# Sorting samples to experts in a mixture-of-experts block: an eight-largest operation, another order of loads and engine programs, and common code for the last stores

## The edit

The samples of the first block of each expert are no longer placed by a one-hot product on TensorE. Row e of a small tile holds the row numbers of the samples of expert e and zeros elsewhere, and one VectorE `max` gives the eight largest of each of the 8 partitions. Input rows now have the padding ahead of the samples. The table for later blocks is made after the first quarter of block 0 on TensorE. The first `w_in` is loaded by SyncE's queue instead of ScalarE's. The residual rows are loaded by SyncE, one plain DMA of 64 KB for each sample, and the indirect loads of GpSimd are gone. SyncE's loads stand in another order, `w_in` and the columns three blocks ahead. The warm-up is 8 and 7 matmuls instead of 5, 4 and 3. The raw product of block 0 takes two samples at a time (8 matmuls of 128 columns instead of 4 of 256). Within an iteration ScalarE and VectorE take their tasks in another order, and the last block is written to a tile of its own and stored by code behind the branches.

```diff
-    WARM_UP = (5, 4, 3)
+    WARM_UP = (8, 7)
...
         def samples(eng, t):
-            at = QUAD * t
+            at = QUAD * (t - E)
             return nc.values_load_multi_w_load_instructions(
-                table[0:1, at:at + QUAD], engines=[eng.engine], min_val=0, max_val=ROWS - 1,
+                first_rows[t:t + 1, 0:QUAD] if t < E else table[0:1, at:at + QUAD], engines=[eng.engine], min_val=0, max_val=ROWS - 1,
                 skip_runtime_bounds_check_because="the sort places rows 0 to ROWS - 1")[1]
...
-                                  xT_loaded[t % XT_RING], 16)
-        def rows_of(t, tile):
-            return bass.IndirectOffsetOnAxis(ap=row_of[:, 2 * t + tile:2 * t + tile + 1], axis=0)
-        def load_x(pool, t):
+                                  first_x_loaded[j % 2] if t == 0 else xT_loaded[t % XT_RING], 16)
+        def load_x(eng, t):
             if t >= X_RING:
-                pool.wait_ge(stored[t % X_RING], 4 * loads_of(t - X_RING, X_RING))
-            for tile in range(2):
-                pool.indirect_dma_start(xs[:, t % X_RING, tile, :], None, xr.rearrange("o s h -> (o s) h"),
-                                        rows_of(t, tile)).then_inc(x_loaded[t % X_RING], 16)
-        def store(eng, t, slots):
+                eng.wait_ge(stored[t % X_RING], 4 * loads_of(t - X_RING, X_RING))
+            rows = samples(eng, t)
+            for j in range(QUAD):
+                eng.dma_start(slot(t, j), xr[bass.ds(rows[j], 1), :, :].rearrange("o s h -> (o s) h")).then_inc(
+                    x_loaded[t % X_RING], 16)
+        def store(eng, t, slots, done=None):
...
+                    stored[t % X_RING] if done is None else done, 16)
+        def last_rows(eng):
+            end = eng.value_load(table[0:1, T_LAST:T_LAST + 1], min_val=QUAD, max_val=LATER)
+            return nc.values_load_multi_w_load_instructions(
+                table[0:1, bass.ds(end - QUAD, QUAD)], engines=[eng.engine], min_val=0, max_val=ROWS - 1,
+                skip_runtime_bounds_check_because="the sort places rows 0 to ROWS - 1")[1]
+        def store_last(eng, rows, slots):
+            for j in slots:
+                eng.wait_ge(last_y_ready, j // 2 + 1)
+                eng.dma_start(out[bass.ds(rows[j], 1), :, :].rearrange("o s h -> (o s) h"),
+                              last_y[(j % 2) * S:(j % 2 + 1) * S, j // 2, :]).then_inc(last_stored, 16)
...
         def _(sp):
-            sp.wait_ge(idx_loaded, 16)
+            load_first_wi(sp, 0)
             sp.dma_start(first_bias[:, :, :], par[0:2, :, 3 * H:3 * H + IC].rearrange("e p c -> p e c")).then_inc(first_bias_loaded, 16)
             sp.wait_ge(samples_ready, 1)
             load_xT(sp, 0, (0, 1))
                              max_dma_last_dim=PIECE).then_inc(first_wo_loaded[i], 16)
             load_first_wi(sp, 1)
             load_xT(sp, 1)
+            load_wi(sp, 2, 2)
+            load_xT(sp, 2)
+            load_wo(sp, 1, 1)
             load_params(sp, 0, 0)
-            load_wi(sp, 2, 2)
-            load_wo(sp, 1, 1)
-            load_xT(sp, 2)
+            load_x(sp, 0)
             load_params(sp, 1, 1)
             load_wo(sp, 2, 2)
+            load_x(sp, 1)
+            load_wi(sp, 3, 3)
             load_params(sp, 2, 2)
-            def iteration(t, ahead):
-                if ahead:
-                    e = expert(sp, t + 2)
-                    load_wi(sp, t + 2, e)
-                    load_xT(sp, t + 2)
-                    load_params(sp, t + 2, e)
+            load_xT(sp, 3)
+            load_x(sp, 2)
+            def iteration(t, blocks):
+                if t + 3 < blocks:
+                    load_wi(sp, t + 3, expert(sp, t + 3))
+                    load_xT(sp, t + 3)
+                if t + 2 < blocks:
+                    load_wo(sp, t + 2, expert(sp, t + 2))
                 if t >= 2:
                     store(sp, t - 2, (2, 3))
...
-                if t >= 1:
-                    store(sp, t - 1, (0, 1))
-                if ahead:
-                    load_wo(sp, t + 2, e)
+                if t + 2 < blocks:
+                    load_params(sp, t + 2, expert(sp, t + 2))
+                    load_x(sp, t + 2)
+                store(sp, t - 1, (0, 1))
             def end(t):
-                iteration(t - 2, False)
-                iteration(t - 1, False)
-                store(sp, t - 2, (2, 3))
-                store(sp, t - 1, (0, 1, 2))
+                iteration(t - 3, t)
+                iteration(t - 2, t)
+                iteration(t - 1, t)
+                store(sp, t - 2, (2, 3), last_stored)
                 for i in range(X_RING):
-                    sp.wait_ge(stored[i], 4 * 16 * len(range(i, t, X_RING)))
+                    sp.wait_ge(stored[i], 4 * 16 * len(range(i, t - 1, X_RING)) - (32 if i == (t - 2) % X_RING else 0))
             sp.wait_ge(table_ready, 1)
             n = entry(sp, T_BLOCKS, MAX_BLOCKS, E)
-            for t in range(1, MIN_BLOCKS - 2):
-                iteration(t, True)
-            from_block(sp, n, MIN_BLOCKS, lambda t, _: iteration(t - 2, True), end)
+            for t in range(1, MIN_BLOCKS - 3):
+                iteration(t, MIN_BLOCKS)
+            from_block(sp, n, MIN_BLOCKS, lambda t, _: iteration(t - 3, t + 1), end)
+            rows = last_rows(sp)
+            store_last(sp, rows, (0, 1, 2))
+            sp.wait_ge(last_stored, 6 * 16)
...
-            iota(expert_iota[:, :, :], [[1, E], [0, QUAD]], 0)
-            iota(sample_less[:, :], [[-1, SLOTS]], -B, 1)
-            iota(place_iota[:, :, :], [[0, E], [1, QUAD]], 0)
-            iota(table_base[:, 0:SLOTS], [[1, SLOTS]], B)
+            iota(which_expert[:, :], [[0, 1]], 0, 1)
+            iota(sample_row[:, :], [[1, B]], SLOTS)
+            iota(candidates[:, B:B + QUAD], [[1, QUAD]], 0, QUAD)
+            pool.wait_ge(fills_done, 2)
+            nc.gpsimd.affine_select(out=behind[:, :], in_=ones[:, 0:B], compare_op=ALU.is_gt, fill=0.0, base=0,
+                                    pattern=[[1, B]], channel_multiplier=-1).then_inc(const_step, 1)
             iota(fours[:, :], [[QUAD, MAX_BLOCKS - E]], QUAD)
             iota(slot_iota[:, :], [[1, LATER]], FIRST)
-            pool.wait_ge(const_step, 7)
-            for half in range(2):
-                iota(row_base[half * S:(half + 1) * S, :], [[2 * S, SLOTS // 2]], (B + half) * S, 1)
+            iota(sample_less[:, :], [[-1, LATER]], SLOTS - FIRST, 1)
+            iota(table_base[:, 0:LATER], [[1, LATER]], FIRST)
...
             def residual(t):
-                pool.wait_ge(x_loaded[t % X_RING], 2 * loads_of(t, X_RING))
+                pool.wait_ge(x_loaded[t % X_RING], 4 * loads_of(t, X_RING))
...
-                if ahead:
-                    load_x(pool, t + 2)
...
-            pool.wait_ge(rows_ready, 2)
-            load_x(pool, 0)
-            load_x(pool, 1)
             residual(0)
             root(0, 0)
             residual(1)
             root(0, 1)
-            load_x(pool, 2)
-            load_x(pool, 3)
...
-            load_first_wi(act, 0)
...
             def iteration(t, has_next):
                 if has_next:
                     wi_high(t + 1, 0)
                 else:
                     wo_high(t, 0)
+                gelu(t, 0)
+                h_high(t, 0)
                 if t >= 3:
                     deviations(t - 2, 1)
-                gelu(t, 0)
-                h_high(t, 0)
...
-                store(act, t - 1, (3,))
...
             wi_high(2, 0)
             wi_high(2, 1)
+            x_high(2)
             wo_high(1, 0)
-            deviations(0, 0)
             gelu(1, 0)
             h_high(1, 0)
-            x_high(2)
             gelu(1, 1)
             h_high(1, 1)
-            deviations(0, 1)
             wo_high(1, 1)
             gelu(1, 2)
             h_high(1, 2)
+            deviations(0, 0)
             gelu(1, 3)
             h_high(1, 3)
+            deviations(0, 1)
             for t in range(2, MIN_BLOCKS - 1):
                 iteration(t, True)
             with_next(act, n, MIN_BLOCKS - 1, iteration, end)
+            act.wait_ge(last_mean_done, 1)
+            squared(0)
+            rows = last_rows(act)
+            store_last(act, rows, (3,))
...
+            dve.wait_ge(const_step, 3)
+            nc.vector.scalar_tensor_tensor(candidates[:, 0:B], idx_i[0:E, 0:B], which_expert[:, 0:1], sample_row[:, :],
+                                           ALU.is_equal, ALU.mult).then_inc(picked, 1)
+            dve.wait_ge(picked, 1)
+            nc.vector.max(first_rows[:, :], candidates[:, :]).then_inc(samples_ready, 1)
             chain(nc.vector.tensor_copy(key[:, :], idx_i[:, :]))
             own = key[:, B:B + 1]
-            dve.wait_ge(const_step, 4)
-            nc.vector.scalar_tensor_tensor(same[:, :], key[:, 0:B], own, before[:, :], ALU.is_equal, ALU.mult,
+            dve.wait_ge(const_step, 8)
```

(161 more changed lines are left out.)

66 lines of the change are left out of this document (30 added, 36 removed).

## The computation

```python
Wi_b = Wi[expert_idx]; bi_b = bi[expert_idx]; Wo_b = Wo[expert_idx]; bo_b = bo[expert_idx]
g_b = gamma[expert_idx]; be_b = beta[expert_idx]
h = gelu(einsum('bsh,bhi->bsi', x, Wi_b) + bi_b[:, None, :], approximate=False)
o = einsum('bsi,bih->bsh', h, Wo_b) + bo_b[:, None, :]
r = o + x
mu = mean(r, axis=-1, keepdims=True)
var = mean(square(r - mu), axis=-1, keepdims=True)
y = (r - mu) * rsqrt(var + 1e-12) * g_b[:, None, :] + be_b[:, None, :]
```

## Baseline

| | us |
|---|---|
| time, median of 3 runs | 129.19 (128.59 to 130.44) |
| time of the profiled execution | 128.92 |
| span of the profiled execution | 127.2 |
| TensorE idle between 20 and 56 us of the span | 4.6 |
| TensorE idle between 56 and 118 us | 0.0 |
| last matmul of the second product starts | 118.30 |
| last store issued (ScalarE's queue) | 121.75, for 0.58 |

### Its profile

How to read it: one execution, slowest core, us unless ns; L and a number is a source line. 1 busy time by engine, 2 the same in 40 slices (tenths; PEclk the granted TensorE clock), 3 DMA queues, 4 the chain that set the end, 5 groups by cost and what they waited for, 6 DMA issues and landing times.

```text
span 127.2 us, 2766 instructions
## 1 busy us (share of the span) xinstructions
PE 112.7 (89%) x888; PEld 110.1 (87%) x888; DVE 100.5 (79%) x191; ACT 95.6 (75%) x186; POOL 62.4 (49%) x84
## 2 busy tenths in 40 slices
PE   6999999958899957999999999999999999999200
PEld 6889989948899947999999999999999999999200
DVE  3462478869887679999999999999999899765610
ACT  3353993895999979799999999999999895553000
POOL 4037205072882889485664937656493057202300
PEclk9999999999999999999999999999999999999975
DMA  2799999999399829996996699699693010110220
GB/s 81 274 318 247 394 411 408 412 417 334 78 362 402 294 63 206 420 363 143 383 392 215 192 403 360 140 408 379 208 277 107 0 41 12 29 46 6 66 70 8
DMA packets 15510, 29.80 MB, mean 234 GB/s; under 512 B 2240, under 2 KB 9152, under 8 KB 15488
## 3 DMA queue, kind: packets, MB, share of 16 engines
q1 hardware_dynamic: 13920, 25.94, 58.2%
q0 software_dynamic: 864, 2.36, 5.9%
q10 hardware_dynamic: 704, 1.25, 2.9%
HBM read 27.18 MB, written 2.36 MB: 232 GB/s over the span
## 4 chain that ended last, share of the span: by engine, by line
PE 52%; DMA 15%; DVE 7%; POOL 6%; issue 6%; SPq 5%; ACT 4%; DVEq 0%; POOLq 0%; ACTq 0%
DMA wo_in<-w_out 9%; PE sums_ps L817 8%; PE preact L788 8%; PE preact L762 8%; PE sums_ps L762 8%; PE preact L761 8%; PE sums_ps L761 8%; DMA xs<-x_rows,row_of 6%; POOL rstd L387 2%; PE preact L741 2%; SPq L253 2%; POOL xs L377 2%; ACT squares L485 2%; DVE wo_r L621 2%; POOL xs L265 2%
## 5 line engine op out<-in xcount | busy, mean ns | idle before, releaser
L817 PE MATMUL sums_ps<-wo_r,h_lo 128*128 128x256 f32 x136 | 39.0, 287 | 3.2 <-DVE wo_r L621 2.3
L788 PE MATMUL preact<-xT_r,wi_lo 128*128 128x256 f32 x140 | 39.7, 284 | 1.4 <-issue 1.4
L761 PE MATMUL preact<-xT_r,wi_hi 128*128 128x256 f32 x140 | 39.4, 281 | 0.0
L762 PE MATMUL preact<-xT_r,wi_hi 128*128 128x256 f32 x140 | 39.3, 281 | 0.0
L761 PE MATMUL sums_ps<-wo_r,h_hi 128*128 128x256 f32 x136 | 38.3, 281 | 0.0
L762 PE MATMUL sums_ps<-wo_r,h_hi 128*128 128x256 f32 x136 | 38.2, 281 | 0.0
L817 PEld LDWEIGHTS sums_ps<-wo_r,h_lo 128*128 128x128 f32 x136 | 25.6, 188 | 4.0 <-issue 2.5
L788 PEld LDWEIGHTS preact<-xT_r,wi_lo 128*128 128x128 f32 x140 | 26.4, 188 | 1.7 <-issue 1.6
L265 POOL DMA_INDIRECT xs<-x_rows,row_of x18 | 22.2, 1233 | 10.1 <-DVE row_of L608 5.7
L633 DVE TENSOR_TENSOR h_lo<-preact,h_hi 128x512 fp32r<-128x512 f32 x34 | 23.3, 684 | 4.7 <-ACT h_hi L477 4.4
L761 PEld LDWEIGHTS preact<-xT_r,wi_hi 128*128 128x128 f32 x140 | 26.4, 189 | 0.0
(11 more groups left out here) (70 smaller groups left out, 112.3 us busy)
## 6 DMA issues: line engine op xcount, KB each, us to landing
wo_in<-w_out SPq DMA_DIRECT2D x8, 1024.0 KB, 5.7
wi_in<-w_in SPq DMA_DIRECT2D x7, 1024.0 KB, 9.4
params<-vectors SPq DMA_DIRECT2D x9, 388.0 KB, 8.6
y_rows<-xs SPq DMA_DIRECT2D x35, 64.0 KB, 2.4
xT_in<-x_columns SPq DMA_DIRECT2D x34, 64.0 KB
wi_in<-w_in ACTq DMA_DIRECT2D x2, 512.0 KB, 3.7
wo_in<-w_out SPq DMA_DIRECT2D x2, 512.0 KB, 4.4
wi_in<-w_in SPq DMA_DIRECT2D x2, 512.0 KB, 8.3
```

The costliest lines, as they stand in the source:

```text
L761: nc.tensor.matmul(columns, weight, parts[:, 0, :], start=False, stop=False)
L762: return nc.tensor.matmul(columns, weight, parts[:, 1, :], start=False, stop=stop)
L788: nc.tensor.matmul(columns, wi_lo[:, t % 2, c, k, :], xT_r[:, t % 2, k, 0, :], start=(k == 0), stop=False)
L817: nc.tensor.matmul(columns, h_lo[:, t % 2, c, tokens], wo_r[:, t % 2, c, 0, :], start=(c == 0), stop=False)
```

## On the chip

Run time went down by 4.5%.

The changed kernel took 123.27 us (median of 5, 122.47 to 125.73), the kernel before 130.03 (median of 5). The ratio is 0.955, with a 95% interval of 0.950 to 0.959 (the two medians alone give 0.948): 4.5% faster.

A forecast was written before the change was run, and what follows sets the result against it. The prediction took TensorE to bound the kernel, never waiting from 48.55 us to its last matmul. Its sum was 129.2 - 3.7 (waits) - 0.4 (start) - 0.4 (tail) = 124.7 us, with a range of 122.4 to 127.4.

The forecast's parts named there:

- 3.7 of the 4.6 us of waits are saved: TensorE's waits between 20 and 56 us, laid to the second expert's w_out and GpSimd's residual rows: 3.7 us saved.
- The second w_out lands 2.3 us sooner, as fewer bytes go ahead of it: Early loads: 388 KB of vectors and 512 KB of residual rows no longer ahead or beside; 2.3 us at 385 GB/s.
- The rows of block 0 are known 1.2 us sooner: Start of the kernel: block 0's row numbers were to be known about 1.2 us sooner.
- 0.4 us at the start: Earlier rows, longer unbroken warm-up, raw work from near 8 or 9 us, table's products behind it (0.3 us): 0.4 us saved.
- 0.4 us in the tail, by some branches: After the last sum: same chain to the store, code behind it shorter by some branches, 0.4 us saved.
- The way to end slower: VectorE and ScalarE too full, waits return; slow start costs 1.5 us; SyncE holds loads behind stores: about 131 us, slower 0.05.

## Looking back

### Why the prediction was right, and which of its steps were not

The prediction was 124.7 us with a range of 122.4 to 127.4, and the measured 123.27 us lies within. It named the right stretch. But its terms were off on all sides, and that the sum came this close is partly luck: the waits were over-sized by 1.7 us, the start and the tail under-sized by 0.5 and 1.2.

**Main cause.** The largest part of the gain, 2.7 of 5.2 us of span by the traces, lies between TensorE's first three-part matmul and its last; 1.6 us lie behind the last matmul and 0.9 ahead of the first. All of the 2.7 us is won by about 35 us of the span, where TensorE had four waits of 1.45, 0.37, 0.32 and 0.16 us for parts made by ScalarE and VectorE, and now has one of 0.36. Listed are 1.9 us of this; the rest is what each stop costs beside its listed wait (from matmul start to matmul start the first took 1.72 us, and the next step is 0.20 instead of 0.12). These waits went because ScalarE can start on the second w_out at 22.66 us instead of 23.98, and because VectorE makes the low part of the third columns at 22.21 us, ahead of that w_out, instead of at 27.50. Two experiments show that loads and task order are needed together. With the residual rows loaded by GpSimd at its old places, ScalarE started on the second w_out at 24.41 us, TensorE waited 1.35 and 0.65 us near 28 and 33, was 1.9 us behind by then, and the kernel took 126.1 us (ratio to the kernel before 0.980 instead of 0.957). With the old task order of ScalarE and VectorE, VectorE stood still 4.36 us for rows that come later now, TensorE waited 3.03 us near 29, and the kernel took 126.65 us (ratio 0.981). These two costs can't be added up, as each variant keeps the rest of the change.

**"3.7 of the 4.6 us of waits are saved": over-sized.** 2.0 us were saved. The sum took the stretch as limited by two late arrivals that can be made early, the second w_out and the residual rows. The first came out so. The second gave nothing net: the wait of 2.31 us for the rows' chain went, but waits of 1.04 and 1.20 us took its place. The last of them ends 10.53 us behind the first task of ScalarE that needs the third expert's vectors. SyncE asked for these at 22.93 us, behind the fourth w_in, and ScalarE waited for the w_in until 33.03 us and for the vectors until 34.51. The DMA engines had no room left to bring them sooner: their share between 20 and 56 us rose from 0.86 to 1.04. Whether the vectors asked for ahead of the w_in would help was not tested.

**"The second w_out lands 2.3 us sooner, as fewer bytes go ahead of it": wrong by size.** It landed at 22.63 us instead of 23.96, 1.3 us sooner. The step counted 900 KB that no longer go ahead of it and left out the 256 KB of the third columns that now do; by its own rate of 385 GB/s that leaves 1.7 us. SyncE also issued it later, at 13.39 us instead of 11.90, behind these four column loads of 0.5 us each. That issue time matters was shown by putting the vectors and eight row loads ahead of the third w_in: the third w_in went out 7.4 us later, the DMA engines moved 276 instead of 362 GB/s from 8 to 20 us, and the kernel took 127.6 us, 3.9 more than the changed one, where the bytes alone were put at 1.7. Behind a wait of 4.18 us TensorE also ran some 25 steps at 0.21 instead of 0.12 us; how much of the 3.9 this is, no run separates.

**"The rows of block 0 are known 1.2 us sooner": wrong.** The `max` ended at 4.19 us, where the table of before was written at 4.05 to 4.23. The sort is shorter, but its input came later: the experts' numbers, 4.1 KB, took 2.9 us to land instead of 1.6, and SyncE's queue now issues the first w_in in the same microsecond, where ScalarE's queue did so behind them. That this is the reason was not tested by itself.

**"0.4 us at the start": the mechanism was right, its worth was not.** The step counted on a shorter raw product at TensorE's fast rate. TensorE was fast when the raw product began: 16 records took 1.95 us, where a warm-up of 5 and 4 matmuls left them at 3.44. The first three-part matmul came 0.9 us sooner than before. But with the short warm-up, and that matmul 1.0 us later, the kernel took 123.8 us against 123.7: nothing. The microsecond is lost again in the wait for the third expert's vectors, whose landing sets when TensorE's last wait ends (10.53 us behind it in both kernels). The warm-up records show two rates: 0.24 us each for the first 16 (3.78 us), and 0.14 each for 14 of them in a trace where the rise fell between the two groups (1.93 us); the profile's granted clock is 1.00 from 0 to 8 us all the same, so here only the records show it. By the Trainium skill, "TensorE: Matmul & The Clock Gate", part on the clock gate, TensorE runs at 1.2 GHz until it has been kept busy, and then at 2.4. The warm-up records agree with this.

**"0.4 us in the tail, by some branches": a quarter of its size.** It was 1.6 us. From ScalarE's last store to the end of the span it took 5.45 us before and 3.35 after, and with the last stores put back into the branches 5.5 us, at 125.8 us in all. Some 0.5 us of this is given back ahead of the store, since ScalarE reaches its last square 0.48 us after the mean instead of 0.02. That it is the way out of the nested branches that costs the time behind the store fits this but was not tested by itself.

**The way to end slower did not come about.** The prediction feared that VectorE and ScalarE can't carry a TensorE that runs ahead. VectorE was as full as before in the steady stretch from 56 to 68 us (11.79 of 12 us, before 11.86) and TensorE never waited there, nor did the waits return later. SyncE's queue did hold loads back by microseconds when eight row loads were put ahead of the third w_in.

### What to carry to other kernels

Where DMA engines, TensorE and its helpers are all nearly full, read a queue by issue time as well as by bytes: eight small DMAs ahead of one large one kept SyncE for 6 us, and the DMA engines ran short meanwhile. Before you credit a change with a wait that is gone, compare the two traces at matmuls that stand equally far from the last one: here a wait of 2.31 us went and two of 2.24 us together took its place. A start that is a microsecond sooner is worth only what the later waits on a DMA leave of it; test it by making it slow. And look behind the last store: from ScalarE's last store to the end were 5.45 us here, of which moving the last stores out of the branches saved 2.1.

### What the runs showed of the hardware

- TensorE kept its rate through waits of 2.37 us and less. Behind waits of 3.03 us (old task order) and 4.18 us (eight row loads ahead of the third w_in) it had lost it: matmuls followed at 0.21 us instead of 0.12, with a granted clock of 0.50 from 30 to 32 us in both kernels, which is the lower of its two levels (1.2 of 2.4 GHz). It was 1.00 again from 34 us in the first and from 36 us in the second.
- A load of 64 KB of residual rows counts 80 packets when SyncE issues it (2880 more packets on its queue for 36 loads) and 32 when GpSimd does (1152 for 36). With DMA shares of 1.03 and 1.04 between 8 and 44 us, the two kernels moved 344 and 366 GB/s. The Trainium skill, "DMA: Bandwidth & Descriptors", section on why small descriptors are slow, states a fixed overhead for each packet. The direction in these two traces agrees, though their other loads stand in another order too. The variant with fewer packets was nevertheless slower.
- The same 4.1 KB load took 1.6 us before, and 2.9 us in the changed kernel (2.5 to 2.9 in the traces of its variants), where 1 MB is issued on another queue at the same time. No run changes this alone.
